# Cross attention with projected queries and scores in 64x32 tiles, one batch per pass

**Profile.** How to read it: one execution, slowest core, us unless ns; L and a number is a source line. 1 busy time by engine, 2 the same in 40 slices (tenths; PEclk the granted TensorE clock), 3 DMA queues, 4 the chain that set the end, 5 groups by cost and what they waited for, 6 DMA issues and landing times. The chain is left out here.

```text
span 2408.6 us, 53871 instructions
## 1 busy us (share of the span) xinstructions
PE 2207.2 (92%) x20169; PEld 1499.8 (62%) x20264; DVE 1460.2 (61%) x3301; ACT 1105.0 (46%) x2365; POOL 886.2 (37%) x1263
## 2 busy tenths in 40 slices
PE   8889999999999988889999999999999699659996
PEld 6656666666666665556666666666666477536664
DVE  2388887888788884735555555555555377652221
ACT  2333333333333331166666666666666177612221
POOL 2101111111111100036666666666665377633442
PEclk9999999999999998989999999999999799859998
DMA  6400000000000002300000000000000023322330
GB/s 233 128 2 1 0 0 0 0 0 0 0 0 0 0 1 63 92 9 0 0 0 0 0 0 0 0 0 0 0 0 1 1 70 104 100 90 96 104 106 23
DMA packets 49051, 73.76 MB, mean 31 GB/s; under 512 B 5986, under 2 KB 37815, under 8 KB 49001
## 3 DMA queue, kind: packets, MB, share of 16 engines
q1 hardware_dynamic: 45928, 64.99, 8.3%
q0 software_dynamic: 3072, 8.07, 1.1%
HBM read 52.40 MB, written 20.97 MB: 30 GB/s over the span
## 5 line engine op out<-in xcount | busy, mean ns | idle before, releaser
L398 PE MATMUL B_ps_s<-B_xk,B_xT 128*32 128x308 f32 x4096 | 278.1, 423 | 9.2 <-DVE B_xk L664 9.2
L1562 DVE TENSOR_TENSOR D_att<-D_ps_s,D_dexp 128x1024 f32<-128x1024 f32 x128 | 156.8, 1225 | 192.4 <-PE D_ps_s L1231 153.9
L1132 POOL TENSOR_SCALAR_AFFINE_SELECT D_att<-D_att 128x1024 f32<-128x1024 f32 x128 | 139.9, 1093 | 264.1 <-DVE D_att L1562 264.1
L419 PE MATMUL B_ps_m<-B_wo,B_oT 128*128 128x256 f32 x1024 | 233.6, 384 | 2.1 <-ACT B_oT L557 2.1
L398 PEld LDWEIGHTS B_ps_s<-B_xk,B_xT 128*32 128x32 f32 x4096 | 129.4, 109 | 142.4 <-issue 13.1
L419 PEld LDWEIGHTS B_ps_m<-B_wo,B_oT 128*128 128x128 f32 x1024 | 190.7, 190 | 39.8 <-issue 12.8
L525 ACT ACTIVATE B_prob<-B_prob 128x616 f32<-128x616 f32 x128 | 92.9, 725 | 241.8 <-DVE B_prob L636 241.8
L314 POOL TENSOR_TENSOR B_veps<-B_mv,eps 128x2 f32<-128x2 f32 x32 | 6.2, 194 | 508.7 <-DVE B_mv L618 508.7
L1140 POOL TENSOR_TENSOR D_orms<-D_oms,D_half 128x32 f32<-128x32 f32 x32 | 174.0, 5436 | 2.7
L1231 PE MATMUL D_ps_s<-D_q2T,D_kT 32*128 32x256 f32 x1024 | 146.7, 402 | 0.0
L1380 ACT ACTIVATE D_dexp<-D_ps_e 128x1024 f32<-128x1024 f32 x128 | 131.7, 1029 | 14.8 <-PE D_ps_e L1223 14.5
(11 more groups left out here) (312 smaller groups left out, 4772.8 us busy)
## 6 DMA issues: line engine op xcount, KB each, us to landing
A_xT<-in_xT SPq DMA_DIRECT2D x16, 512.0 KB, 4.0
res<-in_x SPq DMA_DIRECT2D x16, 512.0 KB, 4.4
x_d<-res SPq DMA_DIRECT2D x8, 1024.0 KB, 4.5
wi<-in_L_ffn_wi SPq DMA_DIRECT2D x8, 1024.0 KB, 5.0
wo<-in_L_ffn_wo SPq DMA_DIRECT2D x8, 1024.0 KB, 7.5
out<-E_fin SPq DMA_DIRECT2D x7, 1024.0 KB, 7.1
C_wgu<-in_L_ffn_gate_up SPq DMA_DIRECT2D x8, 512.0 KB, 3.8
C_wdn<-in_L_ffn_down_proj SPq DMA_DIRECT2D x8, 256.0 KB, 2.8
```

The source lines that it names most:

```text
L398: last = nc.tensor.matmul(ps_s[u % 2][q * G:(q + 1) * G, g, 0:HQ * S], xT[:, par, k, (2 * u + g) * G:(2 * u + g + 1) * G], xk[:, par, k].r ...
L419: last = nc.tensor.matmul(ps_m[:, bank, 0:D], oT[:, m, t * P:(t + 1) * P], wo[:, m], start=m == 0, stop=m == MT - 1)
L1132: nc.gpsimd.affine_select(out=att[:, n % 2], in_=att[:, n % 2], compare_op=ALU.is_ge, fill=0.0, base=0, pattern=[[0, HT], [1, P]], channel ...
L1562: nc.vector.tensor_tensor(att[:, n % 2].rearrange("p h i -> p (h i)"), ps_s[:].rearrange("p a n -> p (a n)"), dexp[:, n % 2], ALU.mult).th ...
```

**Starting point.**

- median of 3 runs: 2410.85 us (2410.24 to 2411.73)
- the profiled execution: 2410.96 us, span 2408.6 us
- busy in the span: TensorE 2207.2 us (92%), VectorE 1460.2, ScalarE 1105.0, GpSimd 886.2
- the touched stage, from 103 to 918 us: TensorE busy 782.28 us, VectorE 654.62, ScalarE 293.36, GpSimd 96.91
- inside it, from 300 to 700 us: TensorE busy 392.62 us, VectorE 331.92, granted clock 1.00

**Computes.**

```python
# x: (32, 256, 256), ctx_512: (32, 77, 128), float32; 16 heads of 64
def _L0_xattn_ref(q, kv, Wq, Wk, Wv, Wo, bo):        # Wq 256x1024, Wk, Wv 128x1024, Wo 1024x256
    scale = HEAD_DIM ** (-0.5)
    qh = (q @ Wq).reshape(B, N, NUM_HEADS, HEAD_DIM).transpose(0, 2, 1, 3)
    kh = (kv @ Wk).reshape(B, M, NUM_HEADS, HEAD_DIM).transpose(0, 2, 1, 3)
    vh = (kv @ Wv).reshape(B, M, NUM_HEADS, HEAD_DIM).transpose(0, 2, 1, 3)
    scores = jnp.einsum('bhnd,bhmd->bhnm', qh, kh) * scale
    attn = jax.nn.softmax(scores, axis=-1)
    out = jnp.einsum('bhnm,bhmd->bhnd', attn, vh)
    out = out.transpose(0, 2, 1, 3).reshape(B, N, INNER)
    return out @ Wo + bo
...
x = _layernorm(x + _L0_xattn_ref(x, ctx_512, ...), axis=-1)
```

**Patch.** Queries are projected for each batch (`project_q`, into the new tile `qT`), the fold is gone, and the scores are products of `qT` and `kT`: one matmul for each head and each 32 tokens, with a contraction over 64 rows and 77 columns of keys. The two heads of a pair lie in the two halves of the rows and go to different PSUM banks, so that eight 64x32 tiles are in use. The keys are projected per batch, `xT`, `kT` and `v` have one buffer each, `prob` has four, `pT` and `oT` are laid out anew, and the output copies are cut by PSUM bank instead of by half of the columns. TensorE, ScalarE, VectorE and GpSimd loop over one batch per pass. The query weights are loaded as they are instead of transposed.

```diff
-    GROUPS = [range(0, 3), range(3, 6), range(6, 8)]
-    STEPS = [(k, g) for k in range(KD) for g in range(3)]
-    NA = len(STEPS)
+    NK = 2
+    KM = MT // NK
+    NQ = MT // 2
...
-        xT = sb("xT", [P, 2, KD, T])
-        ctx_k = sb("ctx_k", [P, 2, S])
+        xT = sb("xT", [P, KD, T])
+        qT = sb("qT", [P, MT, T])
+        ctx_k = sb("ctx_k", [P, S])
         ctx_v = sb("ctx_v", [P, KB * G])
-        kT = sb("kT", [P, MT, 2, S])
-        xk = sb("xk", [P, 2, KD, H, S])
-        v = sb("v", [P, 2, KB, HQ, HD])
+        kT = sb("kT", [P, MT, S])
+        v = sb("v", [P, KB, HQ, HD])
         mx = sb("mx", [P, 2, 2 * HQ])
-        prob = sb("prob", [P, 2, 2, HQ, KB * G])
+        prob = sb("prob", [P, U, 2, HQ, KB * G])
         rsum = sb("rsum", [P, U, 2 * HQ])
         rinv = sb("rinv", [P, U, 2 * HQ])
-        pT = sb("pT", [P, KB, HQ, T])
-        oT = sb("oT", [P, MT, T])
+        pT = sb("pT", [P, KB, 2, 2 * U, 2, G])
+        oT = sb("oT", [P, Q, 2, T])
...
-            def stage_keys(j, b, first=False):
+            def stage_keys(b, first=False):
                 if not first:
-                    pool.wait_ge(k_done, j * 3)
+                    pool.wait_ge(k_done, b * NK)
                     pool.sem_inc(seen)
-                nc.gpsimd.tensor_copy(ctx_k[:], ctxT[:, b:b + 2] if first else ctxT[:, bass.ds(b, 2)]).then_inc(ctxk_ready, 1)
+                nc.gpsimd.tensor_copy(ctx_k[:], ctxT[:, b]).then_inc(ctxk_ready, 1)
...
             def project_k(g, bank):
-                for i, m in enumerate(GROUPS[g]):
-                    last = nc.tensor.matmul(ps_m[:, bank, i * 2 * S:(i + 1) * 2 * S], wk[:, m * P:(m + 1) * P],
-                                            ctx_k[:].rearrange("p b s -> p (b s)"), start=True, stop=True)
+                for i in range(KM):
+                    m = g * KM + i
+                    last = nc.tensor.matmul(ps_m[:, bank, i * S:(i + 1) * S], wk[:, m * P:(m + 1) * P], ctx_k[:], start=True, stop=True)
                 last.then_inc(k_done, 1)
 
-            def fold_keys(n, banks):
-                k, g = STEPS[n]
-                for i, m in enumerate(GROUPS[g]):
-                    for c in range(2):
-                        rows = slice(c * HD, (c + 1) * HD)
-                        last = nc.tensor.matmul(ps_m[:, banks[c], i * 2 * S:(i + 1) * 2 * S], wqT[rows, m, k * P:(k + 1) * P],
-                                                kT[rows, m].rearrange("p b s -> p (b s)"), start=True, stop=True)
-                last.then_inc(xk_done, 1)
+            def project_q(n, bank):
+                for i in range(2):
+                    m = 2 * n + i
+                    for k in range(KD):
+                        last = nc.tensor.matmul(ps_m[:, bank, i * T:(i + 1) * T], wq[:, k, m * P:(m + 1) * P], xT[:, k],
+                                                start=k == 0, stop=k == KD - 1)
+                last.then_inc(q_done, 1)
 
             def project_v(kb, bank, col, last):
                 for q in range(Q):
...
                 if last:
                     mm.then_inc(v_done, 1)
 
-            def project_values(b, bank0, bank1, free0, free1):
-                pe.wait_ge(ctxv_ready, b + 1)
-                free0()
-                project_v(0, bank0, 0, False)
-                project_v(1, bank0, HQ * HD, True)
-                free1()
-                project_v(2, bank1, 0, True)
-            def scores(u, par):
+            def scores(u):
+
+                pe.sem_inc(pe_seen)
                 for g in range(2):
-                    for k in range(KD):
+                    for r in range(2):
+                        col = (2 * g + r) * S
                         for q in range(Q):
-                            last = nc.tensor.matmul(
-                                ps_s[u % 2][q * G:(q + 1) * G, g, 0:HQ * S], xT[:, par, k, (2 * u + g) * G:(2 * u + g + 1) * G],
-                                xk[:, par, k].rearrange("p (r q c) s -> p q r (c s)", r=2, q=Q)[:, q],
-                                start=k == 0, stop=k == KD - 1)
+                            for c in range(2):
+                                rows = slice(c * HD, (c + 1) * HD)
+                                last = nc.tensor.matmul(ps_s[u % 2][q * G:(q + 1) * G, c, col:col + S],
+                                                        qT[rows, r * Q + q, (2 * u + g) * G:(2 * u + g + 1) * G],
+                                                        kT[rows, r * Q + q], start=True, stop=True)
                 last.then_inc(s_done, 1)
 
-            def values(b, par):
+            def values(b):
                 pe.wait_ge(pT_ready, b * U + U)
                 pe.wait_ge(v_ready, b * 2 + 2)
                 for r in range(2):
...
                         for q in range(Q):
                             rows = slice(q * G, (q + 1) * G)
                             for c in range(2):
-                                last = nc.tensor.matmul(ps_m[c * HD:(c + 1) * HD, q, r * T:(r + 1) * T], v[rows, par, kb, 2 * r + c],
-                                                        pT[rows, kb, 2 * r + c], start=kb == 0, stop=kb == KB - 1)
+                                last = nc.tensor.matmul(ps_m[c * HD:(c + 1) * HD, q, r * T:(r + 1) * T], v[rows, kb, 2 * r + c],
+                                                        pT[rows, kb, c, :, r], start=kb == 0, stop=kb == KB - 1)
                 last.then_inc(av_done, 1)
 
             def project_out(b, t, bank):
-                pe.wait_ge(oT_ready, b * 2 + 2)
-                for m in range(MT):
-                    last = nc.tensor.matmul(ps_m[:, bank, 0:D], oT[:, m, t * P:(t + 1) * P], wo[:, m],
-                                            start=m == 0, stop=m == MT - 1)
+                for q in range(Q):
+                    if t == 0 and q % 2 == 0:
+                        pe.wait_ge(oT_ready, b * 2 + 1 + q // 2)
+                    for r in range(2):
+                        last = nc.tensor.matmul(ps_m[:, bank, 0:D], oT[:, q, r, t * P:(t + 1) * P], wo[:, r * Q + q],
+                                                start=q + r == 0, stop=q + r == Q)
                 last.then_inc(w_done, 1)
 
...
+            def project_values(b, prev):
+                pe.wait_ge(ctxv_ready, b + 1)
+                if prev:
+                    pe.wait_ge(res_ready, b * 2 - 1)
+                project_v(0, 0, 0, False)
+                project_v(1, 0, HQ * HD, True)
+                if prev:
+                    pe.wait_ge(res_ready, b * 2)
+                project_v(2, 1, 0, True)
+
+            def project_keys(b):
+
+                pe.wait_ge(ctxk_ready, b + 1)
+                project_k(0, 3)
+                pe.wait_ge(xT_ready, b + 1)
+                project_k(1, 2)
+
+            def project_queries(b):
+                pe.wait_ge(xT_ready, b + 1)
+                for n in range(NQ):
+                    if n >= 2:
+                        pe.wait_ge(q_ready, b * NQ + (n - 1))
+                    else:
+                        pe.wait_ge(k_ready, b * NK + (2 - n))
+                    project_q(n, 3 - n % 2)
+
+            def body(b, prev=True, more=True):
                 nb = b + 1
                 pe.wait_ge(sub_ready, b * U + 1)
...
+                scores(2)
                 pe.wait_ge(sub_ready, b * U + 2)
...
+                scores(3)
                 if prev:
                     project_out(b - 1, 0, 0)
+                if more:
+                    transpose_x(nb, 2)
+                if prev:
                     project_out(b - 1, 1, 1)
...
                 if more:
...
+                    project_keys(nb)
+                    project_queries(nb)
+                project_values(b, prev)
                 if more:
...
                     pe.wait_ge(sub_ready, b * U + 3)
...
+                    pe.wait_ge(q_ready, nb * NQ + NQ)
+                    scores(0)
                     pe.wait_ge(sub_ready, b * U + 4)
...
+                    scores(1)
+                pe.wait_ge(v_ready, b * 2 + 2)
+                values(b)
 
             pe.wait_ge(w_loaded, 80)
...
+            transpose_x(0, 2)
+            project_keys(0)
+            project_queries(0)
+            pe.wait_ge(q_ready, NQ)
+            scores(0)
+            scores(1)
+            body(0, prev=False)
+            with pe.Fori(1, B - 1) as b:
+                body(b)
+            body(B - 1, more=False)
             project_out(B - 1, 0, 0)
             project_out(B - 1, 1, 1)
 
...
+            def copy_k(b, g, bank):
+                act.wait_ge(k_done, b * NK + (g + 1))
+                nc.scalar.activation(kT[:, g * KM:(g + 1) * KM].rearrange("p m s -> p (m s)"), ps_m[:, bank, 0:KM * S], ACT.Copy)\
+                    .then_inc(k_ready, 1)
+
+            def copy_q(b):
+                for n in range(NQ):
+                    act.wait_ge(q_done, b * NQ + (n + 1))
```

(187 more changed lines are left out.)

63 lines of the change are left out of this document (5 added, 58 removed).

**Predicted.** TensorE was taken to bound the stage; per batch 7.4 + 1.8 + 6.9 - 12.5 = +3.6 us, over 31 batches +112 us, with 2515 us expected and a range of 2445 to 2585 us.

**Effect.** Change in run time: -0.24%.

| | before | after |
|---|---|---|
| median of 12 runs | 2412.48 us (2410.11 to 2415.18) | 2406.20 us (2402.28 to 2410.80) |
| ratio | | 0.9976, interval 0.9968 to 0.9984 |
| the profiled execution | 2410.96 us, span 2408.6 us | 2410.80 us, span 2409.1 us |
| matmul records in the program | 20169 | 24521 |
| VectorE busy | 1460.2 us | 1427.1 us |

The kernel became 0.24% faster, 6.3 us by the medians. The profiled execution was the slowest of the twelve, so its span is no measure of the change; what follows reads the stage itself.

The account below looks back on a forecast made before the run.

Parts of the forecast that it names:

- the new scores: On TensorE, 256 score records a batch, twice as many as before, at 27 ns each: 6.9 us a batch added.
- two dense runs of records: Basis of the score cost: 96 records in 2.85 us and 16 in 0.65 us, both about 25 ns a record.
- Whether records or columns set the new scores: Score matmuls: streaming a quarter of the columns over eight tiles nearly free, time per record decides, taken as 27 ns.
- The other side: Score records at about 10 ns, 2.6 us a batch, kernel near 2389 us; 6% for faster by over 0.2%.
- The query projection: Added on TensorE per batch: 16 full matmuls of 256 columns, shaped like the output projection, 7.4 us.
- The key projection: On TensorE per batch: becomes 16 records of 77 columns behind full weight loads, put at 1.8 us.
- that the copies fall under other matmuls: Single buffers in the stage: claimed to cost little because copies run during other matmuls; no size given.
- The fold: Removed from TensorE per batch: 43.4/16 = 2.7 us.
- paired key projection: Half of it removed from TensorE per batch: 17.0/16 = 1.1 us.
- TensorE as the bound: In the stage, TensorE busy 98.16 us of 100, VectorE 83.04; neither VectorE nor ScalarE takes over after the change.

**Why the prediction was wrong.**

The forecast was 2515 us, 4.3% slower; measured were 2406.2 us against 2412.5, 0.24% faster (ratio 0.9976). The main cause is one number: the new scores take 3.3 us of TensorE's time a batch, 12.9 ns for each of 256 records, and the forecast had 6.9 us from 27 ns. That alone is 3.6 us a batch and 112 us over 31 batches, the whole forecast loss. With 3.3 us in its place the prediction's sum comes to nothing, and nothing is nearly what happened: 12.9 us a batch went and 12.8 came.

- **The failing step: reading two dense runs of records as a floor.** The two were 96 value records of 256 columns in 2.85 us and 16 records of 128 columns in 0.65 us. The prediction found no row with records closer than about 25 ns and took 27 ns for the new scores, though it said that those rows had streaming to do at that rate. They were at streaming speed and not at a floor: over the whole array a record of 256 columns takes 219 ns (the output projection, 16 records in 3.5 us), so over eight tiles it takes 27 ns, and the value records show 28.9; 128 columns over four tiles are 27 ns as well. With the value matmuls cut to half the columns and twice the records, the kernel rose only from 2406 to 2419 us and the values from 2.78 to 3.12 us a batch, where a floor of 27 ns would have added 84 us. With the score records halved in columns and doubled in number the kernel rose to 2504 us at 11.6 ns a record: the floor is there, at less than half of what was assumed.
- **Whether records or columns set the new scores: right.** The prediction let the count of records decide. Doubling the records at the same columns cost 98 us (2.6 us in each steady batch), doubling the columns at the same records 38 us (1.4 us), and changing the order of the tiles nothing (2404.5 us).
- **The other side, named with its price:** a floor near 10 ns, scores of 2.6 us, 2389 us. The mechanism is what happened, and the 6% were for this side; the kernel only just reached it, 0.24% where more than 0.2% was asked. The scores came to 3.3 us instead of 2.6, which takes 22 us back.
- **The query projection: right**, 7.11 us against 7.4. **The key projection: right in its own time**, 1.9 us against 1.8. Its columns did not set it: with no wait behind them the 16 records of 77 columns took 109 ns each, where streaming at the output projection's rate would be 66, and the eight records of only 16 columns that the prediction went by start 111 ns apart.
- **Wrong behind it: that the copies fall under other matmuls.** The first query group waits for both key copies instead of the one that frees its bank, and TensorE stands idle for 0.52 us in every batch, so that the keys cost 2.42 us. With that wait put right the kernel took 2380.4 us, 26 us less, four times what the change gained.
- **The fold: undersized.** 2.7 us of busy time were struck off; from start to start, with its waits for copies, it was 3.1 us a batch, 14 us over the stage.
- **Small slips in the sum.** The 17.0 us of paired key projection are 112 records, seven pairs of batches, so 1.2 us a batch and not 1.1. And the sum gives 2411 + 112 = 2523 us; the forecast says 2515 and gives no reason for the 8 us.
- **TensorE as the bound: right.** VectorE fell from 83 to 79 us in 100, and with the wait put right TensorE was busy for 100.00 us of 100.
- **Not asked: one batch per pass.** The prediction said nothing of the shorter loop. With one batch per pass nothing is lost, but two batches of the new code in one pass cost 183 us (2563 us against 2380, both with the wait put right), with 0.97 MB of instruction loads in 400 us and stops of up to 3 us inside the scores. The old pass of two batches, with about 1300 matmul and load records, fitted; the new code with its doubled score records, 1840 of them, does not.

Why so large an exchange moved the time so little: scores and fold lost 8.4 us a batch (8.56 to 3.30, and 3.14 gone), the query projection put 7.1 back, and keys per batch with their wait 1.2. What remained, 0.23 us in 24.7 a batch or 7 us over the stage, is close to the measured 6.3.

**What to carry to other kernels.**

Before a dense run of small matmuls is read as a floor, work out what its columns cost over the tiles in use; only a run that is slower than its streaming shows the cost of a record. When small tiles multiply the records, count the records of one loop pass too: a pass of 1840 matmul and load records cost 183 us here, more than any of the tiling gained. A wait for a group's last copy where the first one frees the bank is worth a look even where TensorE is busy for 98% of the time: here the trace showed 0.52 us idle, and 0.68 us were gained.

**What the runs showed of the hardware.**

- Time per record of float32 matmuls in tiles, each record with its own weight load, from start to start over three to four batches, with the streaming in brackets as the 219 ns of 256 columns over the whole array give it, shared among the tiles: 11.6 ns for 39 and 38 columns in 64x32 tiles, 12.9 for 77, 18.2 for 154 (16.5), 19.5 for 77 columns in 64x64 tiles (16.5), 16.3 for 128 columns in 32x64 tiles (13.7), 28.9 for 256 (27.4). Where streaming exceeds the floor each is 1.5 to 3 ns above it; a program's float32 matmul is two such records.
- The Trainium skill, page "TensorEngine Tiling (Array Packing)", section "Instruction Overhead", gives each matmul some 60 cycles, so that few columns cost as much as 60. At 2.4 GHz that is 25 ns; a float32 matmul of 39 columns took 23 ns for its two records here, so the rule comes close for the program's matmul and would be twice too high for a record of the trace.
- A loop pass of TensorE that is too long shows as stops put down to issue inside one group of records, with 16 KB instruction packets through the stage: 59 and 63 in 400 us with 1840 and 1808 matmul and load records a pass, and none from 300 to 700 us in the kernels with up to 1432.
- Such stops lower the clock: behind them it was granted at 0.50, the 1.2 GHz level, and 16 records of 256 columns took 5.60 us instead of 3.72.
